# Filler matmuls in the gaps of the first attention, its elementwise work divided anew, and x of tile 0 loaded as two halves

## The diff under test

Tile 0 of x is loaded as rows 0 to 63 on SyncE's queue and rows 64 to 127 on ScalarE's queue, ahead of the parameters; VectorE waits for both. A new function `fill` runs 128x128 matmuls of the identity into `ffn_bank`, which the first step of the attention overwrites later: 24 after the transposes of tile 0, 16 after those of tile 1, 8 after the first step of tile 0. The quantisation of x tile 2 goes from ScalarE to VectorE, that of context 3 from VectorE to ScalarE, that of context 5 from ScalarE to VectorE. The cast of weight block 0 goes from GpSimd to ScalarE, and GpSimd's next cast waits until VectorE has centred its four contexts. TensorE's steps for tiles 0 to 2 are put in another order, with the transposes of tile 2 one step later.

```diff
@@ -26,9 +26,10 @@
     EPS = 1e-5
     PAIR = 2
     PAIRS = KT // PAIR
-    ACT_W = (1, 6)
-    POOL_W = (0, 2, 3, 4, 5, 7)
-    ACT_CTX0, DVE_CTX0 = (0, 1, 2, 4, 5, 6, 7), (3,)
+    ACT_W = (0, 1, 6)
+    POOL_W = (2, 3, 4, 5, 7)
+    ACT_CTX0, DVE_CTX0 = (0, 1, 2, 3, 4, 6, 7), (5,)
+    ACT_X, DVE_X = (0, 1, 3, 4, 5, 6, 7), (2,)
     POOL_CENTRED0, DVE_CENTRED0 = (0, 1, 4, 5), (2, 3, 6, 7)
     ACT_XT, DVE_XT = (2, 3, 4, 5), (0, 1, 6, 7)
     LATE_BIAS = TPB
@@ -150,6 +151,7 @@
                       (slice(HB + HB // 2, D), yT_bank[:, 0:HB // 2]))
 
 
+        first_lower_in = sem("first_lower_in")
         params_in, bias_in = sem("params_in"), sem("bias_in")
         x_in = [sem(f"x_in{i}") for i in range(NT)]
         ctx_in = [sem(f"ctx_in{i}") for i in range(KT)]
@@ -163,7 +165,7 @@
 
         x_stats_ready, x_mv_ready, x_var_ready = sem("x_stats_ready"), sem("x_mv_ready"), sem("x_var_ready")
         x_alpha_ready, x_nmean_ready, x_delta_ready = sem("x_alpha_ready"), sem("x_nmean_ready"), sem("x_delta_ready")
-        x_u8_ready, xT_ready = sem("x_u8_ready"), sem("xT_ready")
+        x_u8_act, x_u8_dve, xT_ready = sem("x_u8_act"), sem("x_u8_dve"), sem("xT_ready")
         aT_act, aT_dve = sem("aT_act"), sem("aT_dve")
 
         ctx_u8_dve = sem("ctx_u8_dve")
@@ -209,7 +211,7 @@
                         sp.wait_ge(ctx_u8_dve, DVE_CTX0.index(k) + 1)
                 sp.dma_start(ctx_raw[:, k, :], ctx_rows[b, k // PAIR, k % PAIR]).then_inc(ctx_in[k], 16)
 
-            load_x(0)
+            sp.dma_start(y[0:P // 2, 0, :], x_rows[0][0:P // 2]).then_inc(x_in[0], 16)
             load_x(1)
             load_ctx(0, 0)
             load_x(2)
@@ -327,7 +329,7 @@
             centre_ctx(0, 4)
             centre_ctx(0, 5)
             x_root(3)
-            cast_w(0)
+            pool.wait_ge(ctx_q_dve, len(DVE_CENTRED0))
             cast_w(2)
             y_root(0)
             cast_w(3)
@@ -367,6 +369,7 @@
 
         @block.scalar
         def _(act):
+            act.dma_start(y[P // 2:P, 0, :], x_rows[0][P // 2:P]).then_inc(first_lower_in, 16)
             act.dma_start(par[:, :], params).then_inc(params_in, 16)
             act.wait_ge(params_in, 16)
             nc.scalar.activation(tanh_g[:, :], par[:, 0:2], ACT.Tanh).then_inc(tanh_ready, 1)
@@ -384,7 +387,7 @@
             def quantise_x(t):
                 act.wait_ge(x_delta_ready, t + 1)
                 nc.scalar.activation(x_u8[:, t, :], y[:, t, :], ACT.Identity, bias=x_delta[:, t:t + 1],
-                                     scale=x_alpha[:, t:t + 1]).then_inc(x_u8_ready, 1)
+                                     scale=x_alpha[:, t:t + 1]).then_inc(x_u8_act, 1)
 
             def cast_w(k):
                 act.wait_ge(w_in[k], 16)
@@ -415,15 +418,14 @@
             quantise_x(0)
             quantise_ctx(0, 0)
             quantise_x(1)
-            quantise_ctx(0, 1)
-            quantise_ctx(0, 2)
-            quantise_x(2)
-            quantise_ctx(0, 4)
+            for k in range(1, 5):
+                quantise_ctx(0, k)
             keep_xT(2)
-            for k in range(5, KT):
-                quantise_ctx(0, k)
+            quantise_ctx(0, 6)
+            quantise_ctx(0, 7)
             quantise_x(3)
             keep_xT(3)
+            cast_w(0)
             cast_w(1)
             normalise(0)
             keep_high(0)
@@ -457,6 +459,8 @@
         @block.vector
         def _(dve):
             def x_half_statistics(t, h):
+                if t == 0:
+                    dve.wait_ge(first_lower_in, 16)
                 dve.wait_ge(x_in[t], 16)
                 nc.vector.bn_stats(x_stats[:, t, h, :], y[:, t, half(h)]).then_inc(x_stats_ready, 1)
 
@@ -474,6 +478,11 @@
                 for h in range(NH):
                     x_half_statistics(t, h)
                 x_moments(t)
+
+            def quantise_x(t):
+                dve.wait_ge(x_delta_ready, t + 1)
+                nc.vector.tensor_scalar(x_u8[:, t, :], y[:, t, :], x_alpha[:, t:t + 1], x_delta[:, t:t + 1], ALU.mult,
+                                        ALU.add).then_inc(x_u8_dve, 1)
 
             def keep_xT(t):
                 dve.wait_ge(xT_ready, bank_T_count(t))
@@ -569,8 +578,9 @@
             keep_xT(0)
             keep_xT(1)
             centre_ctx(2)
-            quantise_ctx(3)
+            quantise_x(2)
             centre_ctx(3)
+            quantise_ctx(5)
             x_statistics(3)
             centre_ctx(6)
             centre_ctx(7)
@@ -681,7 +691,10 @@
         @block.tensor
         def _(pe):
             def transpose_x(t):
-                pe.wait_ge(x_u8_ready, t + 1)
+                if t in DVE_X:
+                    pe.wait_ge(x_u8_dve, DVE_X.index(t) + 1)
+                else:
+                    pe.wait_ge(x_u8_act, ACT_X.index(t) + 1)
                 pairs = x_u8[:, t, :].bitcast(bf16)
                 for j in range(PAIRS):
                     cols = slice(j * P, (j + 1) * P)
@@ -699,6 +712,11 @@
             def transpose_y(t):
                 for h in range(NH):
                     transpose_y_half(t, h)
+
+            def fill(n):
+                with pe.Fori(0, n // KT) as _:
+                    for _ in range(KT):
+                        nc.tensor.matmul(ffn_bank[:, 0:P], ident_bf[:, :], ident_bf[:, :], start=True, stop=True)
 
             def attention_step(bank, t, k):
                 for h in range(NH):
@@ -786,17 +804,21 @@
                     pe.wait_ge(aT_dve, DVE_XT.index(t) + 1)
 
             transpose_x(0)
+            fill(24)
             transpose_x(1)
+            fill(16)
             xT_kept(0)
             ctx_ready(0)
             first_attention((0,), (0,))
+            fill(8)
             ctx_ready(1)
             first_attention((0,), (1,))
             xT_kept(1)
             first_attention((1,), range(2))
+            ctx_ready(2)
+            first_attention((0,), (2,))
             transpose_x(2)
-            ctx_ready(2)
-            first_attention((0, 1), (2,))
+            first_attention((1,), (2,))
             ctx_ready(3)
             first_attention((0, 1), (3,))
             xT_kept(2)
@@ -804,16 +826,16 @@
             ctx_ready(4)
             first_attention((0, 1), (4,))
             ctx_ready(5)
-            first_attention((0,), (5,))
+            first_attention((0, 1), (5,))
             first_attention((2,), (4,))
             ctx_ready(6)
             first_attention((0,), (6,))
-            first_attention((1,), (5,))
+            first_attention((2,), (5,))
             ctx_ready(7)
             first_attention((0,), (7,))
             transpose_x(3)
             first_attention((1,), range(6, KT))
-            first_attention((2,), range(5, KT))
+            first_attention((2,), range(6, KT))
             xT_kept(3)
             pe.wait_ge(y_ready, 1)
             first_attention((3,), range(7))
```

## What the kernel has to compute

```python
def fake_quant(x, scale, zp):
    q = jnp.clip(jnp.round(x / scale + zp), 0.0, 255.0)
    return (q - zp) * scale

def xattn(x1, x2, x1_scale, x1_zp, x2_scale, x2_zp):
    return jnp.matmul(fake_quant(x1, x1_scale, x1_zp), fake_quant(x2, x2_scale, x2_zp))

def ffn(x, weight, weight_scale, bias):
    return jnp.einsum('bsi,oi->bso', x, weight * weight_scale) + bias

# x (2, 512, 1024), ctx (2, 1024, 1024), weight (1024, 1024), all float32
x = x + jnp.tanh(g_xattn[0]) * xattn(layernorm(x), ctx, ...)
x = x + jnp.tanh(g_ffn[0]) * ffn(layernorm(x), weight, weight_scale, bias)
```

## Where the time went without the edit

| | before |
|---|---|
| median of 3 runs | 111.23 us (111.04 to 112.0) |
| time of the profiled execution | 111.28 us |
| span in the profile | 109.5 us |
| TensorE (PE) busy | 100.6 us, 92% |
| VectorE (DVE) busy | 80.0 us, 73% |
| GpSimd (POOL) busy | 57.9 us, 53% |
| ScalarE (ACT) busy | 52.1 us, 48% |
| mean granted TensorE clock | 0.982 |

### Profiler output for the unedited kernel

One profiled execution on the slowest core, in us unless ns is written; L12 is line 12 of the kernel. 1 busy time (PEld: TensorE's weight loads), 2 busy tenths in 40 slices (PEclk: granted clock), 3 DMA queues, 4 the chain that ended last, 5 costly groups with the idle time before them and its releaser, 6 DMA issues.

```text
span 109.5 us, 1571 instructions
## 1 busy us (share of the span) xinstructions
PE 100.6 (92%) x567; PEld 54.5 (50%) x570; DVE 80.0 (73%) x131; ACT 52.1 (48%) x49; POOL 57.9 (53%) x71
## 2 busy tenths in 40 slices
PE   2991499999999999999999999999999999999990
PEld 2990144444546446446455444464464554644660
DVE  0395976578898999993508538889879999999221
ACT  4029969954794458999977000445261030030000
POOL 3236722951893027989999970222099999000000
PEclk9999959999999999999999999999999999999998
DMA  1999999999999999600134044000000400040431
GB/s 55 392 269 423 415 420 410 407 409 409 410 409 412 407 407 407 265 6 3 58 139 192 0 192 192 0 3 6 0 0 0 186 6 0 0 192 6 192 144 51
DMA packets 6344, 21.60 MB, mean 197 GB/s; under 512 B 832, under 2 KB 1088, under 8 KB 6336
## 3 DMA queue, kind: packets, MB, share of 16 engines
q1 hardware_dynamic: 6192, 21.50, 50.0%
q10 hardware_dynamic: 144, 0.00, 0.1%
HBM read 17.31 MB, written 4.19 MB: 196 GB/s over the span
## 4 chain that ended last, share of the span: by engine, by line
PE 79%; ACT 8%; DVE 4%; DMA 3%; POOL 2%; issue 1%; ACTq 0%
PE spare_bank L722 25%; PE ffn_bank L722 19%; PE att_bank L705 8%; PE yT_bank L705 5%; ACT ctx_u L381 5%; PE yT_bank L696 5%; PE ffn_bank L767 5%; PE ffn_bank L705 4%; DMA y<-x 3%; PE spare_bank L705 3%; ACT x_u L386 2%; PE yT_bank L767 2%; PE att_bank L696 2%; DVE ctx_q L492 2%; DVE x_stats L461 1%; POOL ctx_q L299 1%
## 5 line engine op out<-in xcount | busy, mean ns | idle before, releaser
L312 POOL TENSOR_TENSOR y<-y,bias_g 128x1024 f32<-128x1024 f32 x8 | 21.6, 2715 | 0.2 <-DVE y L531 0.2
L402 ACT ACTIVATE norm<-y,y_beta,y_alpha 128x1024 f32<-128x1024 f32 (+1 forms) x9 | 10.2, 1145 | 18.1 <-POOL y_beta L291 15.8
L381 ACT ACTIVATE ctx_u<-ctx_raw,par,inv 128x1024 uint8<-128x1024 f32 x15 | 18.0, 1230 | 0.0
L299 POOL TENSOR_SCALAR ctx_q<-ctx_u,nzero 128x1024 bf16<-128x1024 uint8 x12 | 13.3, 1114 | 5.6 <-ACT ctx_u L381 5.4
L461 DVE BATCH_NORM_STATS2 x_stats<-y 128x6 f32<-128x512 f32 x16 | 10.2, 681 | 6.8 <-DMA y<-x 6.8
L722 PE MATMUL spare_bank<-w,n_lo 128*128 128x512 f16 x64 | 14.6, 379 | 0.0
L722 PE MATMUL spare_bank<-w,n_hi 128*128 128x512 f16 x64 | 14.6, 379 | 0.0
L288 POOL TENSOR_TENSOR y_alpha<-y_var,neg_half 128x1 f32<-128x1 f32 x8 | 4.4, 548 | 19.1 <-DVE y_var L502 19.1
L555 DVE SCALAR_TENSOR_TENSOR w_differs<-w,w_raw 128x1024 uint8<-128x1024 f16 x8 | 14.1, 1785 | 0.0
L705 PE MATMUL att_bank<-ctx_q,aT 128*128 128x512 bf16 x47 | 12.6, 394 | 1.4 <-DVE aT L480 0.9
L386 ACT ACTIVATE x_u<-y,x_delta,x_alpha 128x1024 uint8<-128x1024 f32 x8 | 9.9, 1233 | 2.8 <-POOL x_delta L283 2.8
(11 more groups left out here) (76 smaller groups left out, 142.9 us busy)
## 6 DMA issues: line engine op xcount, KB each, us to landing
ctx_raw<-ctx_kv SPq DMA_DIRECT2D x16, 512.0 KB, 14.8
y<-x SPq DMA_DIRECT2D x8, 512.0 KB, 13.5
w_raw<-w_t SPq DMA_DIRECT2D x8, 512.0 KB, 15.3
out<-y SPq DMA_DIRECT2D x7, 512.0 KB, 2.6
bias_g<-bias SPq DMA_DIRECT2D x1, 512.0 KB, 17.4
out<-y SPq DMA_DIRECT2D x1, 256.0 KB, 2.0
out<-y SPq DMA_DIRECT2D x2, 128.0 KB, 1.9
par<-params ACTq DMA_DIRECT2D x1, 3.5 KB, 3.9
```

Of the source, the lines that this page charges most:

```text
L299: nc.gpsimd.tensor_scalar(ctx_q[:, k, :], ctx_u8[:, k, :], nzero2[:, :], 1.0, ALU.add, ALU.mult).then_inc(ctx_q_pool, 1)
L312: nc.gpsimd.tensor_tensor(y[:, t, :], y[:, t, :], bias_g[:, :], ALU.add).then_inc(y_bias_ready, 1)
L381: nc.scalar.activation(ctx_u8[:, k, :], ctx_raw[:, k, :], ACT.Identity, bias=zero2, scale=inv2[:, :]).then_inc(ctx_u8_ready, 1)
L402: nc.scalar.activation(norm[:, t % 2, cols], y[:, t, cols], ACT.Identity, bias=y_beta[:, t:t + 1], scale=y_alpha[:, t:t + 1]).then_inc(nor ...
```

## Timing with the edit

The kernel now needs 0.56% more time.

The changed kernel takes 111.47 us (median of 14 runs, 111.04 to 112.49) against 111.16 us for the kernel before in the same comparison. The ratio is 1.0056, 95% interval 1.003 to 1.0083: it is slower by about half a per cent, where 1.4% faster was forecast. A second comparison, on the chip of the last three experiments, gave 0.9996 (0.9957 to 1.0035). The change is thus neutral to slightly slower.

A forecast was written before the change was run, and what follows sets the result against it. The prediction took TensorE to bound nearly the whole run. From 111.2 us it took 1.7 us of lost clock and added back 0.15 us for loops and small misses, giving 109.7 us, range 109.0 to 111.2 us.

The forecast's parts named there:

- the split load of x moves nothing that TensorE waits for: At the start, loading x in two transfers was claimed to leave TensorE's waits unchanged; no size of its own.
- TensorE's wait for the quantised x: Between 8 and 23 us TensorE waits 2.3 us for the quantised x, a wait the fillers go into.
- The clock: Over 12 to 20 us TensorE's granted clock falls to 0.66, then 0.91; against full clock 1.7 us is lost.
- that data keeps pace: Condition on TensorE finishing tiles 0 to 2 1.7 us earlier: its data must arrive in time; no size given.
- The fillers' size: In TensorE's early waits, 24, 16 and 8 fillers at about 45 ns each take 1.1, 0.7 and 0.4 us.
- The new division of the work: Before context 7, ScalarE does one quantisation of 1.1 us less, letting context 7 be ready near 21.4 us.
- The strongest way to the other side: Fillers run at about 80 ns, overfill TensorE's gaps by 0.8 us and the clock still falls: 112.0 us.

The follow-up runs named there:

- the last three experiments: The change measured again, ratio 0.9996; the changed kernel with both halves of x tile 0 on SyncE's queue, 1.0038; the kernel before with the 48 fillers alone, 0.992.

## Review

### Why the prediction was wrong

The forecast was 109.7 us, 1.4% faster; the kernel took 111.47 us, 0.56% slower, outside the range of 109.0 to 111.2 us.

**The main cause: x of tile 0, loaded as two transfers of 64 rows, arrives later, and this eats what the fillers gain.** Fillers are the 48 matmuls of the identity put into TensorE's waits so that its clock stays up. In the kernel before VectorE could read the tile at 4.41 us; in the change at 5.38 us. The first quantisation moved from 7.49 to 8.84 us, and the start of TensorE's unbroken work from 13.39 to 14.74 us. The full clock gave the lost time back just until the last step of tile 0, at 22.83 us against 22.85 us, and the work behind that step took 86.6 to 86.9 us in every profile. With one transfer put back, that start was at 13.45 us and the profiled span 108.5 us instead of 109.7 us (by the medians of the spans 109.15 and 109.7 us), the ratio to the kernel before 0.9951 (0.9906 to 0.9996). With the split load alone in the old kernel the ratio was 1.0152 (1.0049 to 1.0256).

**The step that failed: "the split load of x moves nothing that TensorE waits for".** It had no term in the sum. TensorE's wait for the quantised x, 2.3 us in all, had been read as a gap to be filled; it was also the end of the start chain from the landing of x over statistics, root and quantisation, and whatever delays x moves all behind it. The Trainium skill's page "DMA: Bandwidth & Descriptors", section "Rules for kernel authors", says of two transfers to disjoint partition halves that they serialize, and to use one transfer over 128 partitions. The runs agree that nothing is gained, and show a loss: x was complete at 5.4 to 5.7 us in place of 4.2 to 4.4 us, with the halves on two queues or on one. The parameters, queued behind a half on ScalarE's queue, add 0.38 us: the first quantisation came 3.46 us after x, and 3.08 us after it both in the kernel before and with the parameters put ahead of the half.

**The clock: right in kind, too large in size.** The forecast took 1.7 us from the clock over 12 to 20 us. The fillers did hold it: with them alone in the old kernel the mean clock was 0.996 or more in ten executions of ten. The low clock did lie on TensorE's unbroken work (0.75 over 13.39 to 20 us, 1.65 us lost), and with the fillers step 3 of tile 0, its matmuls with context 3, began 1.53 us earlier. But step 7 began at 21.73 us, only 1.12 us earlier, and the profiled span fell by the same 1.1 us (109.5 to 108.4 us); by the ratio of 0.992 it is 0.8%, 0.9 us. What was missed is the stream of contexts: at full clock TensorE reaches the last blocks before they are ready and waits, 0.24 us for context 7 alone, while ScalarE before it waits 0.47 us for context 6 to land. The forecast had named the condition, that data keeps pace, and taken nothing off for it.

The page "TensorE: Matmul & The Clock Gate" of the Trainium skill, section "What's actually happening", says that the clock gate meets the same kernel differently from run to run. The runs agree: the kernel before had mean clocks from 0.969 to 1.0, and the change fell to 0.985 and 0.984 in 2 of its 26 executions (112.49 and 112.47 us). In the first of these TensorE had idled 2.9 us ahead of the first transposes.

**The fillers' size: put too low, at no cost while the clock is full.** They were put at 1.1, 0.7 and 0.4 us for gaps of 1.9, 0.9 and 0.4 us, from 22 small transposes counted in one microsecond. Such a count takes in every matmul that touches the microsecond, also those that started before it: a stretch of 0.02 us at the same place already shows 4. The fillers measured 1.50, 1.06 and 0.61 us at full clock. They still delayed nothing there: behind the first 24 TensorE waited 0.53 us for the next tile, behind the last 8 0.18 us for a context.

**The new division of the work: wrong.** It was to let context 7 be ready near 21.4 us by taking one quantisation off ScalarE. With fillers and one load, the last step of tile 0, which uses it, starts at 21.74 us with the new division and at 21.73 us with the old. ScalarE only waits longer for context 6 to land, 1.60 us in place of 0.47 us.

**The strongest way to the other side was not the one that came.** It named fillers that overfill their gaps by 0.8 us while the clock falls none the less, for 112.0 us. At full clock nothing of it was seen, and the median does not come from it. But it describes the slowest execution of the change, 112.49 us: there the clock was 0.61 over 12 to 16 us, 16 fillers took 1.91 us, and TensorE began the step with context 1 at 15.85 us, 0.87 us after that context was ready.

### What to carry to other kernels

Before a change at the very start of a kernel is called neutral, follow the first tile from its landing to the first matmul: here what delayed that chain moved all work behind it, and two transfers of half a tile each were not a faster load. Fill the gaps of TensorE where its clock would fall, but count the gain only until it meets the next data that lands. Take the length of a filler from a run of them (24 in 1.50 us) and not from the count in one window. When parts of a change pull in different directions, try each alone: here the fillers alone gave 0.992 and the split alone 1.0152, the whole change 1.0056 in one comparison and 0.9996 in another.

### What the runs showed of the hardware

- Every profile has, near the start, a stretch of about 2 us with nearly fully busy transfer engines and about half the usual rate: 195 to 236 GB/s from 5.25 to 7.25 us with x in one transfer, 244 to 262 GB/s from 3.25 to 5.25 us with x in two halves. With both halves on SyncE's queue there is a second one, 256 GB/s from 7.25 to 9.25 us. The cause is open.
- A transfer of 64 rows was no quicker to issue than one of 128: the first half took 0.59 us on SyncE's queue and the whole tile right behind it 0.56 us, where in the kernel before two whole tiles took 0.86 us together.
- Half a tile on ScalarE's queue ahead of the 3.5 KB of parameters moved their landing from 3.9 us to 5.4 and 5.7 us after issue. Issued ahead of the half they landed after 1.6 us, and alone on the queue, with both halves on SyncE's, after 1.7 us.
